# Gated linear attention over pairs of tokens, sequence by sequence, and a feed-forward layer as three fp32r products with its transposes moved inside

### What does this kernel compute?

```python
def _L0_ffn_ref(x, W1, b1, W2, b2, scale):
    lt = jax.lax.dynamic_slice_in_dim(x, LORA_TOKEN_INDEX, LORA_DIM, axis=1)
    even, odd = lt[:, ::2, :], lt[:, 1::2, :]
    m1 = (even[:, :4, :, None] * odd[:, :4, None, :]).reshape(Bx, Hx, Dx)
    m2 = (even[:, 4:, :, None] * odd[:, 4:, None, :]).reshape(Bx, Dx, Hx)
    h = jnp.einsum('bsd,hd->bsh', x, W1) + scale * jnp.einsum('bsd,bhd->bsh', x, m1) + b1
    h = jax.nn.gelu(h, approximate=False)
    return jnp.einsum('bsh,oh->bso', h, W2) + scale * jnp.einsum('bsh,boh->bso', h, m2) + b2

def _L1_attn_ref(inputs, Wq, Wk, Wg1, Wg2, Wv, Wg, bg, Wo):   # 16 heads, keys of 8, values of 16
    q, k, kg, v = ...                       # projections; kg = inputs @ Wg1 @ Wg2
    gate = jax.nn.silu(inputs @ Wg + bg)
    log_gate = jax.nn.log_sigmoid(kg) / 16
    def step(state, inp):                   # over the tokens
        state = state * gg[..., None] + kk[..., :, None] * vv[..., None, :]
        return (state, jnp.einsum('bhd,bhde->bhe', qq, state))
    o = (o - mean(o)) * lax.rsqrt(var(o) + EPS)      # over the 16 values of a head
    return gate * o @ Wo
```

### What was edited?

In the FFN every fp32 operand becomes a high part rounded to fp32r and a low part (the rest), and each fp32 product becomes three fp32r products, high by high and the two mixed ones. ScalarE rounds, VectorE subtracts. The work goes in four groups of 512 tokens in fixed orders per engine, and each group's norm, transposes and copies run inside the next group. The down product of the last hidden tile is issued apart, behind those of the other seven.

In the GLA tokens are taken in pairs. A unit's scan goes over 512 pairs, with the two decays multiplied; the first token's k·v is carried over the second token's decay and added to the second's (this sum is on VectorE for even units and on GpSimd for odd ones). The second token of a pair reads the state of its pair; the first reads the state before it, with q times its own decay, and its own q·k·v comes from extra products. The projections read every second token, and the two gate weights are multiplied beforehand. Sequence 0 runs all of its 16 units ahead of sequence 1, and its output gates, head norm, output product, norm and transposes are placed between the units of sequence 1. `layer_norm` is no longer called after either layer. The second cross-attention's weights are allocated, and their loads queued, after the FFN instead of at the start. The old bodies, shown above, are replaced; the lines added, cut:

```diff
+    RING = 3
+    PE_ORDER = ([("spread", 0, n) for n in range(PAIRS)] + [("up", 0, f) for f in range(FT)] + [("spread", 1, n) for n in range(PAIRS)]
+                + [(what, 0, t) for what in ("down", "last") for t in range(QT)])
+    for g in range(1, GROUPS):
+        PE_ORDER += [("up", g, f) for f in range(FT)]
+        for k in range(KT):
+            PE_ORDER += [("down", g, 2 * k), ("down", g, 2 * k + 1), ("x_chan", g - 1, k)]
+        PE_ORDER += [("last", g, t) for t in range(QT)]
+    PE_ORDER += [("x_chan", GROUPS - 1, k) for k in range(KT)]
...
+            ACT_ORDER += [("gelu", g, f), ("h_high", g, f)]
...
+    ACT_ORDER += [("x_copy", GROUPS - 1, k) for k in range(KT)]
...
+        DVE_ORDER += [("sum", g, t) for t in range(QT)]
+    DVE_ORDER += [("scaled", GROUPS - 1, 0)]
...
+        w1_high, w1_low = (sb("w1_" + n, [P, B, KT, H], F32R) for n in ("high", "low"))
...
+        h_high, h_low = (sb("hidden_" + n, [P, FT, BANK], F32R) for n in ("high", "low"))
...
+        x_high, x_low = (sb("x_" + n, [P, 2, KT, BANK], F32R) for n in ("high", "low"))
...
+                    pe.wait_ge(by_dve, DVE_AT["x_low", g, KT - 1])
+                    pe.wait_ge(by_dve, DVE_AT["w1_low", b, a // 2])
+                    n = g * FT + a
+                    if n >= RING:
+                        pe.wait_ge(by_act, ACT_AT["gelu", (n - RING) // FT, (n - RING) % FT])
+                    for k in range(KT):
+                        for w, x in (w1_high, x_high), (w1_high, x_low), (w1_low, x_high):
+                            done = nc.tensor.matmul(ring[:, n % RING, :], w[:, b, k, a * P:(a + 1) * P], x[:, g % 2, k, :],
+                                                    start=(k == 0 and w is w1_high and x is x_high), stop=(k == KT - 1 and w is w1_low))
...
+                            pe.wait_ge(by_dve, DVE_AT["w2_low", b, 1])
...
+                            pe.wait_ge(by_dve, DVE_AT["sum", g - 1, a])
...
+                    for f in range(FT - 1) if what == "down" else (FT - 1,):
+                        if a == 0:
+                            pe.wait_ge(by_dve, DVE_AT["h_low", g, f])
+                        for h, w in (h_high, w2_high), (h_high, w2_low), (h_low, w2_high):
+                            done = nc.tensor.matmul(outp[:, a, 0:D], h[:, f, a * P:(a + 1) * P], w[:, b, f, :],
+                                                    start=(f == 0 and h is h_high and w is w2_high), stop=(f == FT - 1 and h is h_low))
...
+                    for t in range(QT):
+                        pe.wait_ge(core.ln_sems[3], TILES * core.nth + g * QT + t + 1)
+                        done = nc.tensor.transpose(turned_to(g, a)[:, t * P:(t + 1) * P], core.x[:, g * QT + t, a * P:(a + 1) * P], core.ident[:, :])
...
+                mine = core.x[:, g * QT:(g + 1) * QT, :]
+                nc.gpsimd.tensor_tensor(mine, mine, b2[:, :].rearrange("p (o c) -> p o c", o=1).to_broadcast([P, QT, D]),
+                                        ALU.add).then_inc(bias_added, 1)
+            for g in range(GROUPS):
+                quarter_power(core, pool, core.nth, g)
...
+                    done = nc.scalar.activation(hidden[:, n % RING, :], ring[:, n % RING, :], ACT.Gelu, bias=b1[:, a:a + 1])
...
+                    done = nc.scalar.copy(h_high[:, a, :], hidden[:, (g * FT + a) % RING, :])
...
+                    done = nc.scalar.copy(core.xT[:, a, g * BANK:(g + 1) * BANK], turned_to(g, a))
...
+                    done = nc.vector.tensor_tensor(low, raw1[:, :, a * D:(a + 1) * D], w1_high[:, g, :, a * D:(a + 1) * D].bitcast(F32), ALU.subtract)
...
+                    done = nc.vector.tensor_tensor(h_low[:, a, :], hidden[:, (g * FT + a) % RING, :], h_high[:, a, :].bitcast(F32), ALU.subtract)
...
+                    dve.wait_ge(by_pe, PE_AT["last", g, a])
+                    nc.vector.tensor_tensor(core.x[:, t, :], outp[:, a, 0:D], core.x[:, t, :], ALU.add).then_inc(by_dve, 1)
+                    dve.wait_ge(by_dve, n)
+                    nc.vector.bn_stats(core.stats[:, t, :], core.x[:, t, :]).then_inc(stats_done, 1)
+                    if a == QT - 1:
+                        dve.wait_ge(stats_done, (g + 1) * QT)
+                        quarter_statistics(core, dve, core.nth, g)
...
+                    quarter_scaled(core, dve, core.nth, g)
...
+    HALF = S // 2
...
+    PER_SEQ = ROUNDS * WIDE
...
+    PROJ = [("k", 0), ("k", 1)] + [("kg", g) for g in range(G)] + [("k", 2), ("k", 3)] + [("q", g) for g in range(G)]
+    VALUES = [("v%d" % i, 2 * b + z) for b in range(B) for z in (1, 0) for i in range(KT)]
+    PROJ += VALUES
...
+    PE_ORDER = [("g1_turned", 0, 0), ("k", 0, 0), ("w_kg", 0, 0)]
...
+    BETWEEN_PE = {2 * j + 1: [GATES[j]] for j in range(len(GATES))}
+    BETWEEN_PE.update({17: [("mean", 0, 0)], 18: [("mean", 1, 0)], 20: [("var", 0, 0)], 21: [("var", 1, 0)]})
+    BETWEEN_PE.update({25 + p: [("out", p, 0)] for p in range(PAIRS)})
+    BETWEEN_PE.update({30: [("x_chan", 0, 0)], 31: [("x_chan", 0, 1)]})
+    for n in range(NU):
+        if n + 2 < NU:
+            PE_ORDER += [("values", n + 2, 0)]
+        if n > 0:
+            PE_ORDER += [("outputs", n - 1, 0)]
+        PE_ORDER += BETWEEN_PE.get(n, [])
+    PE_ORDER += [("outputs", NU - 1, 0), ("x_chan", 1, 0), ("x_chan", 1, 1), ("mean", 2, 0), ("mean", 3, 0), ("var", 2, 0), ("var", 3, 0)]
+    PE_ORDER += [("out", PAIRS + p, 0) for p in range(PAIRS)] + [("x_chan", 2 + j, k) for j in range(QS) for k in range(KT)]
...
+    DVE_ORDER += [("product", 0, 0), ("sum", 0, 0)]
+    BETWEEN_DVE = {18: [("centre", 0, 0)], 19: [("centre", 1, 0)], 23: [("norm", 0, 0)], 24: [("norm", 1, 0)], 28: [("statistics", 0, 0)],
+                   29: [("scaled", 0, 0)], 30: [("statistics", 1, 0)], 31: [("scaled", 1, 0)]}
+    for p in range(PAIRS):
+        BETWEEN_DVE[26 + p] = [("add", 2 * p, 0), ("add", 2 * p + 1, 0)] + BETWEEN_DVE.get(26 + p, [])
+    for n in range(NU):
+        if n + 1 < NU:
+            DVE_ORDER += [("product", n + 1, 0)] + ([("sum", n + 1, 0)] if (n + 1) % 2 == 0 else [])
+        DVE_ORDER += [("scan", n, 0)] + BETWEEN_DVE.get(n, [])
...
+    for q in range(QS):
+        DVE_ORDER += [("add", TSEQ + q * QUARTER + t, 0) for t in range(QUARTER)] + [("statistics", QS + q, 0)]
+    DVE_ORDER += [("scaled", QS + q, 0) for q in range(QS)]
...
+        POOL_ORDER += ([("sum", n + 1, 0)] if n + 1 < NU and (n + 1) % 2 == 1 else []) + [("q_state", n, 0)] + BETWEEN_POOL.get(n, [])
+    POOL_ORDER += [("gated", 2, 0), ("gated", 3, 0), ("power", 2, 0), ("power", 3, 0)]
...
+        kv = sb("kv", [P, 2, 2, HALF])
+        state = sb("state", [P, 2, 1 + HALF])
...
+        def tokens(k, g):
+            b, z = g // 2, g % 2
+            return core.xT[:, k, b * S:(b + 1) * S].rearrange("p (m z) -> p z m", z=2)[:, z, :]
...
+        def states_before_and_of(n):
+            here = state[:, n % 2, 0:HALF]
+            return bass.AP(here.tensor, here.offset, [here.ap[0], [1, 2], here.ap[-1]])
...
+                        done = nc.tensor.matmul(side[:, 1, k * P:(k + 1) * P], g1T[:, k * P:(k + 1) * P], w_g2[:, :], start=True, stop=True)
...
+                        done = nc.tensor.matmul(ring[:, n % 4, :], w[:, k, :], tokens(k, g), start=(k == 0), stop=(k == KT - 1))
...
+                    done = nc.tensor.matmul(acc[:, g, :], every_head[:, :, :].rearrange("p e h -> p (e h)"), both[:, g, :], start=True, stop=True)
...
+                    for z in range(2):
+                        done = nc.tensor.matmul(ring[:, 2 * (g % 2) + z, :], spread[:, e % QUAD, :], v_split[:, quad, columns(2 * b + z)],
+                                                start=True, stop=True)
...
+                    b, i, e = unit(g)
+                    if e == 0:
...
+                        nc.tensor.matmul(acc[:, 0, :], core.ident[:, :], tmp[:, KT * b + i, :], start=True, stop=False)
...
+                    for z in range(2):
+                        done = nc.tensor.matmul(acc[:, z, :], collect[:, e, :], qs[:, g % 2, z, :],
+                                                start=(e == 0 and z == 1), stop=(e == WIDE - 1))
...
+                    done = nc.gpsimd.tensor_tensor(both[:, g, :], qT[:, g, 0, :], kT[:, g, 0, :], ALU.mult)
...
+                    done = nc.gpsimd.tensor_tensor(qT[:, :, 0, :], qT[:, :, 0, :], decay[:, :, 0, :], ALU.mult)
...
+                    done = nc.gpsimd.tensor_tensor(kv[:, g % 2, 0, :], kv[:, g % 2, 0, :], kv[:, g % 2, 1, :], ALU.add)
...
+                    done = nc.gpsimd.tensor_tensor(qs[:, g % 2, :, :], states_before_and_of(g), qT[:, unit(g)[0], :, :], ALU.mult)
...
+                    done = nc.vector.tensor_tensor(kT[:, :, 0, :], kT[:, :, 0, :], decay[:, :, 1, :], ALU.mult)
...
+                    done = nc.vector.tensor_tensor(decay_pair[:, :, :], decay[:, :, 0, :], decay[:, :, 1, :], ALU.mult)
...
+                    done = nc.vector.tensor_tensor(tmp[:, KT * (g // 2) + int(what[-1]), :], ring[:, BANK_OF[what[3:], g], :],
```

(225 more changed lines are left out.)

502 lines of the change are left out of this document (270 added, 232 removed).

### What does the profiler show before the change?

How to read it: one execution, slowest core, us unless ns; L and a number is a source line. 1 busy time by engine, 2 the same in 40 slices (tenths; PEclk the granted TensorE clock), 3 DMA queues, 4 the chain that set the end, 5 groups by cost and what they waited for, 6 DMA issues and landing times. The chain is left out here.

```text
span 1675.5 us, 22082 instructions
## 1 busy us (share of the span) xinstructions
PE 1424.8 (85%) x6865; PEld 875.0 (52%) x6865; DVE 991.1 (59%) x1986; ACT 588.3 (35%) x1110; POOL 689.6 (41%) x980
## 2 busy tenths in 40 slices
PE   7999999999999888899989987666868999549960
PEld 4555555565555486445447653222344455349950
DVE  4666556665566266656562048999176666636646
ACT  2544444444444333133431242000431433137630
POOL 3777887778877914100120011555341002320026
PEclk9999999999999989999999998887989999769985
DMA  3232113121131314721000000000034310154514
GB/s 93 65 99 54 45 38 70 43 52 45 38 69 38 115 64 87 171 55 24 2 0 1 1 0 0 0 0 0 1 73 84 59 21 26 51 173 145 155 57 126
DMA packets 73614, 93.92 MB, mean 56 GB/s; under 512 B 15026, under 2 KB 50883, under 8 KB 73155
## 3 DMA queue, kind: packets, MB, share of 16 engines
q1 hardware_dynamic: 70034, 84.30, 20.5%
q0 software_dynamic: 3072, 8.39, 1.6%
q10 hardware_dynamic: 432, 0.26, 0.0%
HBM read 46.00 MB, written 16.91 MB: 38 GB/s over the span
## 5 line engine op out<-in xcount | busy, mean ns | idle before, releaser
L727 ACT ACTIVATE x_tok<-mla_banks 128x512 f32<-128x512 f32 (+3 forms) x384 | 168.7, 489 | 295.9 <-PE mla_banks L620 283.9
L502 POOL TENSOR_TENSOR mla_sums_by_key<-mla_sums_by_key,x_tok 128x512 f32<-128x512 f32 (+3 forms) x256 | 225.4, 903 | 25.2 <-POOL x_tok L479 11.8
L176 POOL TENSOR_TENSOR ln_rstd<-ln_var_eps,minus_half 128x4 f32<-128x4 f32 x24 | 25.2, 1076 | 347.8 <-DVE ln_var_eps L168 347.8
L800 DVE TENSOR_REDUCE mla_part_max<-mla_banks 128x1 f32<-128x512 f32 (+3 forms) x256 | 132.5, 578 | 59.8 <-PE mla_banks L562 33.9
L636 PE MATMUL mla_banks<-x_tok,mla_v_tok 128*64 128x512 f32 (+3 forms) x768 | 146.4, 502 | 20.4 <-POOL x_tok L479 19.5
L619 PE MATMUL mla_banks<-mla_q_split,mla_k_high 128*128 128x512 f32 (+3 forms) x384 | 147.5, 392 | 0.5 <-DMA mla_q_and_shift<-mla_shift_rows 0.2
L1418 ACT ACTIVATE x_scratch<-x_banks 128x512 f32<-128x512 f32 x160 | 91.0, 599 | 149.7 <-PE x_banks L1344 110.2
L620 PE MATMUL mla_banks<-mla_q_and_shift,mla_k_low_and_one 128*128 128x512 f32 (+3 forms) x384 | 130.3, 348 | 0.0
L1912 PE MATMUL gla_acc<-gla_q_state,gla_collect 128*128 128x512 f32 x128 | 82.7, 780 | 49.6 <-POOL gla_q_state L1988 49.5
L1988 POOL TENSOR_TENSOR gla_q_state<-gla_state,gla_q_chan 128x1024 f32<-128x1024 f32 x32 | 77.1, 2410 | 112.3 <-DVE gla_state L2109 112.3
L1490 DVE TENSOR_REDUCE x_neg_max<-x_banks 128x2 f32<-128x308 f32 x256 | 105.9, 471 | 27.1 <-PE x_banks L1294 26.2
(11 more groups left out here) (281 smaller groups left out, 3179.9 us busy)
## 6 DMA issues: line engine op xcount, KB each, us to landing
mla_k_high<-mla_k_high SPq DMA_DIRECT2D x64, 128.0 KB, 2.3
mla_q_and_shift<-mla_q_split SPq DMA_DIRECT2D x64, 128.0 KB, 2.3
mla_inv_sum<-mla_inverse_sums SPq DMA_DIRECT2D x32, 256.0 KB, 3.9
x_q_stack<-x_chan_high SPq DMA_DIRECT2D x64, 128.0 KB
moe_w<-in_moe_w SPq DMA_DIRECT2D x16, 512.0 KB, 4.4
rows_by_expert<-zeros SPq DMA_DIRECT2D x10, 512.0 KB, 4.1
moe_x_expert<-rows_by_expert SPq DMA_DIRECT2D x8, 640.0 KB, 5.7
results_by_expert<-moe_y_expert SPq DMA_DIRECT2D x8, 640.0 KB, 3.7
```

Of the source, the lines that this page charges most:

```text
L502: nc.gpsimd.tensor_tensor(so_far, before, pT[:, slot + h, 0:n], ALU.add).then_inc(add_done, 1)
L727: nc.scalar.activation(pT[:, c % PR, 0:n], ring_t[:, c % TR, 0:n], ACT.Exp).then_inc(exp_done, 1)
L800: nc.vector.tensor_reduce(dst, side_bank(at)[:, 0:size], AX, ALU.max, negate=True).then_inc(n_free, 1)
```

### How long did it take before?

| what | us |
|---|---|
| median of 3 runs (1681.27 to 1682.5) | 1681.46 |
| the profiled execution's own time | 1677.2 |
| its span in the profile | 1675.5 |
| TensorE busy in the span | 1424.8 (85%) |
| VectorE busy in the span | 991.1 (59%) |
| GpSimd busy in the span | 689.6 (41%) |
| FFN, up to its first statistics | 853 to 975.3 |
| norm after it, up to the GLA's first VectorE instruction | 975.3 to 984.4 |
| GLA projections, up to the first product | 984.4 to 1027.9 |
| GLA units, up to the last scan's end | 1027.9 to 1172 |
| GLA's rest, up to its statistics | 1172 to 1231.3 |
| norm after it | 1231.3 to about 1241 |

### Faster or slower?

Run time went down by 2.3%.

The changed kernel takes 1640.74 us (1639.82 to 1645.45, four runs) against 1681.37: the ratio is 0.9767, 95% interval 0.9747 to 0.9787. That is 40.6 us less, where about 66 were forecast.

| stage | before | after | forecast of the difference |
|---|---|---|---|
| FFN and its norm | 131.6 | 115.8 | -10 |
| GLA projections, to the first product | 43.5 | 47.6 | 0 |
| GLA units, to the last scan's end | 144.2 | 145.1 | -24 |
| GLA's rest and its norm, to the next layer's first VectorE instruction | 70.1 | 38.5 | -34 |
| all that is unchanged, ahead and behind | 1286.1 | 1292.6 | 0 |

What follows compares the result with a forecast made beforehand. The prediction took VectorE to limit the GLA's units and TensorE the FFN. Units 24 us less, the GLA's rest and norm 34 and the FFN 10 sum to 68 less, 1614 us; it forecast 1615 us, between 1596 and 1638.

Steps and rivals of the forecast that it cites:

- The units, 24 us less by the prediction: GLA units: VectorE falls to about 115 us, GpSimd about 100; with stalls the units take 121 us, 24 less.
- halving its mean of 3.27 us: GLA units: the scans' 104.5 us over 1024 tokens become about 53 us over 512 pairs.
- about 115 us for VectorE and 100 for GpSimd side by side: GLA units: busy times after the change, sums and sequence 0's moved work included; stalls put the units at 121 us.
- The sum of a pair at 0.57 us on VectorE and 1.2 on GpSimd: GLA units: sixteen sums on VectorE, half a product's 1.14 us each, add about 10 us; 16 on GpSimd take about 1.2 each.
- The rest behind the last scan, 34 us less: GLA's rest and norm, 59.3 + 10.7 us: only sequence 1's half, about 36 us, stays behind the last scan.
- The feed-forward layer, 10 us less: FFN, limited by TensorE: about 10 us saved on down, as much on up, 18 given back, norm mostly vanishing; 10 less.
- The term for three fp32r products: FFN: a down product goes from 434 ns as two fp32 records to about 354 ns, saving about 10 us of down.
- the give-back of 18 us for the start and the moved transposes: FFN: transposes moved inside and the start with its roundings cost 18 us of the savings.
- The projections, unchanged by the prediction: GLA projections: stay as they are, with less work for TensorE and more for the chain of decays.
- The strongest way to a slower kernel: Roundings pace the FFN and TensorE at clock 0.81 holds the units at 145 us: about 1700 us; slower has chance 0.03.
- the roundings: FFN, part of the strongest way to slower: ScalarE's and VectorE's roundings pace the layer, about 60 us more.

### Why was the prediction right in direction and too large?

The main cause of the measured outcome: the gain, 40.6 us by the medians and 36.0 in the traces, is what the feed-forward layer with its norm lost (15.8 us) and what the attention no longer does behind its last scan (31.6 us), less 4.1 us in its projections, 0.9 in its units and 6.5 in stages that did not change. The halved scans gave the units' stage nothing, since there GpSimd and VectorE take turns at SBUF; that the kernel is faster is due to the other two terms. With GpSimd's multiplications by q cut to a sixteenth in the changed kernel, the same units took 115.0 us instead of 145.1 and the kernel 0.961 of the time before instead of 0.977, with all of TensorE's matmuls in place.

- **The units, 24 us less by the prediction, 0.9 us more in the trace: the step that failed.** The scan was priced by halving its mean of 3.27 us, and the engines by their own busy times, about 115 us for VectorE and 100 for GpSimd side by side; without the work moved in from sequence 0 that is 99.5 us on VectorE, 3.1 a unit. But a scan over 1024 tokens takes 2.28 us alone: with GpSimd's work cut in the kernel before, all 32 had that mean, and the units took 112.5 us. The rest was a wait for GpSimd's 2.35 us, recorded as busy. The turns add up: before, 2.28 + 2.35 = 4.63 us for a unit, whose period was 4.57. After, a pair of units has two scans of 1.21, one sum of 0.69 on VectorE, one of about 1.1 on GpSimd and two multiplications of 2.2 to 2.34, together 8.75; its period is 8.42 us (two products start at 1039.49 and 1047.91), 4.2 us a unit. By their lengths alone the scans' halves bought 1.07 us a unit and the sums took 0.9 of it back; by the periods, 4.57 and 4.2, some 12 us remain. 32 units of 4.2 us are 134.6 of the stage's 145.1, and the other 10.5 take back about as much: the five pairs from 1106.82 us on, which carry sequence 0's gating, the end of its head norm, its residual sums and norm, took 8.8 to 13.4 us each, some 14.5 more in all, and the first pair was 4.1 us shorter than the rest.
- **The sum of a pair at 0.57 us on VectorE and 1.2 on GpSimd: near its size alone (0.69 and about 1.1), wrong together.** Their records have means of 1.95 and 2.14 us. With all of them on VectorE, more work on the engine that was taken for the limit, the units got 4.5 us shorter.
- **The rest behind the last scan, 34 us less: right, with 31.6.** It went from 70.1 to 38.5 us, as sequence 0's half now lies between the units.
- **The feed-forward layer, 10 us less: mis-sized.** The term for three fp32r products held (a down product takes 0.36 us against 0.354 foreseen). The layer with its norm went from 131.6 to 115.8 us, so by subtraction the give-back of 18 us for the start and the moved transposes was some 5 us too large; it was not measured by itself. With this layer alone changed that stage measured 116.1 us, and the kernel took 1665.96 us against 1677.12 for the kernel before.
- **The projections, unchanged by the prediction, took 4.1 us more.** About half of that is the product of the two decays, a VectorE instruction with two SBUF inputs beside GpSimd's q times decay: its record is 3.42 us, where its neighbour of the same shape, k times decay, took 1.23, and VectorE was busy without a gap for 14 us behind it. The other half stays open.
- **Unchanged stages** were 6.5 us longer in the profiled execution, 2.2 ahead of the feed-forward layer and 4.3 behind the attention, where the prediction had nothing. The kernel before with only GpSimd's multiplications cut, which alters neither part, was longer there as well, by 2.5 and 3.2 us, so this does not speak for the change.
- **The strongest way to a slower kernel**, by the prediction, had TensorE hold the units at a clock of 0.81. It was busy for 115 of 145 us at 0.90, stood idle for 27 us until GpSimd's multiplications ended, and was not the limit; the roundings did not pace the feed-forward layer either (ScalarE 64.10, VectorE 79.99 and TensorE 104.75 of 115.70 us).
